# Second-layer gates turned one unit before their item, fewer of them spread by TensorE, and small jobs around the norms moved

### What does this kernel compute?

```python
x = x + 0.5 * L0_ffn(layernorm(x))   # 8 experts of 512, top 2, squared relu, and a shared expert
x = x + L0_attn(layernorm(x))        # 16 heads of 64, window 64
x = x + 0.5 * L0_ffn(layernorm(x))
x = x + 0.5 * L1_ffn(layernorm(x))   # 64 experts of 64, top 8, silu, and a shared expert
x = x + L1_attn(layernorm(x))        # 16 heads of 8, 4 groups of keys, window 64, biases
x = x + 0.5 * L1_ffn(layernorm(x))

# L0_ffn: gates are the two largest softmax values over their sum
# L1_ffn:
aff = xf @ centroids.T
_, idx = top_k(aff + expert_biases, 8)
w = sigmoid(take(aff, idx)); w = w / (w.sum() + 1e-8)      # cw: w at idx, else 0
y = sum_e cw[:, e] * (silu(xf @ W_up[e]) @ W_down[e]) + silu(xf @ Ws_up) @ Ws_down
```

### Which lines change?

- TensorE spreads units 1 to 3 in three of the four F1 items and 1 to 6 in item (5, 0); the rest goes by DMA.
- In front of an F1 item that follows an expert item, the gates are turned and copied in the last unit of the item in front (in the last but one of F0), not in unit 0. Within F1 the gates' computation begins one unit later.
- Within F1, the next norm is turned, split and routed one unit later. Before the items that follow attention, the norm's statistics, its root and the norm itself are made one step earlier.
- The attention's last output is added to x after its last product (unit 2 of F1), one unit earlier than before.
- The first expert pair after attention A0 is scaled and turned at the end of the attention; at the kernel's start VectorE instead of GpSimd scales its first half.
- The start has more warming products (`keep_warm`).

```diff
--- before.py
+++ after.py
@@ -48,11 +48,11 @@
 EPS = 1e-5
 LAST_Y = 5
 Y_UNITS = {"F0": (0, 0, 0), "F1": (1, 2)}
+Y_ADD = {"F0": 1, "F1": 2}
 MASKED = -1e30
 PIECE = 768
-BY_PE = 6
+BY_PE = {(3, 0): 3, (3, 1): 3, (5, 0): 6, (5, 1): 3}
 SPREAD_BUFS = 7
-SPREAD_UNITS = range(BY_PE + 1, NU1)
 CPP = PIECE // 256
 STAGES = 4
 UP0 = (256, 512, 768, 768, 768, 768, 768)
@@ -112,6 +112,19 @@
 
         engine = TAKES[g][self.role]
         return self.sems[engine], sum(t.get(self.role) == engine for t in TAKES[:g + 1])
+
+
+def gates_so_far(ph, it):
+
+    return sum(n for item, n in BY_PE.items() if item < (ph, it))
+
+
+def spread_units(ph, it):
+
+    return range(BY_PE[ph, it] + 1, NU1)
+
+
+SPREAD_ORDER = [(item, c) for item in BY_PE for c in spread_units(*item)]
 
 
 def following(ph, it):
@@ -193,7 +206,7 @@
     (9, "QK", 0, 1), (10, "QK", 1, 1), (12, "QK", 2, 1), (13, "QK", 3, 1), (14, "V", 0, 1), (15, "V", 1, 1)])
 A1 = Attention("A1", 4, DH1, 2, 10, 6, [
     (0, "QK", 2, 0), (3, "QK", 3, 0), (8, "QK", 0, 1), (9, "V", 0, 1), (12, "QK", 1, 1), (15, "V", 1, 1)],
-    early=(10, 12, 13, 14), add_step=2)
+    early=(11, 12, 13, 14), add_step=2)
 ATTENTION = {"A0": A0, "A1": A1}
 BANKS = {kind: a.banks() for kind, a in ATTENTION.items()}
 SUM_LAG = 2
@@ -205,24 +218,25 @@
 PR = 8
 
 
-ACC_OUT, TURN_ACC, X_ADD, XN, XT_LO = LAG - 1, LAG, LAG, LAG + 2, LAG + 4
-RSTD, TURN_XN, XT_HI = {"F0": LAG + 1, "F1": LAG}, {"F0": LAG + 4, "F1": LAG + 3}, {"F0": LAG + 4, "F1": LAG + 3}
-ROUTE = {"F0": LAG + 6, "F1": LAG + 5}
+ACC_OUT, TURN_ACC, X_ADD, XN = LAG - 1, LAG, LAG, LAG + 2
+RSTD, TURN_XN, XT_HI = {"F0": LAG + 1, "F1": LAG}, {"F0": LAG + 4, "F1": LAG + 4}, {"F0": LAG + 4, "F1": LAG + 4}
+XT_LO = {"F0": LAG + 4, "F1": LAG + 5}
+ROUTE = {"F0": LAG + 6, "F1": LAG + 6}
 
 TURN_XE = {0: 0, 3: 1, 6: 2, 10: 3}
 GATED_X = ((0, 0), (1, 1), (3, 2), (7, 3))
 
-A_STATS, A_RSTD, A_XN, A_XT, A_ROUTE = 13, 13, 15, 16, 17
+A_STATS, A_RSTD, A_XN, A_XT, A_ROUTE = 12, 12, 14, 16, 17
 A_UPS = {"A0": (18, 20), "A1": (18, 20, 21)}
 A_ACTS = (20, 22)
 
 
-GATE_ACT = {("F0", "F0"): 12, ("F0", "F1"): 12, ("F1", "F1"): 11, ("A0", "F0"): 18, ("A1", "F1"): 17}
+GATE_ACT = {("F0", "F0"): 12, ("F0", "F1"): 12, ("F1", "F1"): 12, ("A0", "F0"): 18, ("A1", "F1"): 17}
 GATE_SQRT = {("F0", "F0"): 13, ("A0", "F0"): 19}
 GATE_DVE = {
     ("F0", "F0"): {11: (1, 2), 12: (3, 4, 5), 13: (6, 7, 8), 14: (9,)},
     ("F0", "F1"): {11: (1, 2), 12: (3, 4), 13: (5, 6, 7, 8), 14: (9, 10, 11), 15: (12, 13, 14, 15)},
-    ("F1", "F1"): {11: (1, 2, 3), 12: (4, 5, 6, 7), 13: (8, 9, 10, 11), 14: (12, 13, 14, 15)},
+    ("F1", "F1"): {12: (1, 2, 3), 13: (4, 5, 6, 7), 14: (8, 9, 10, 11), 15: (12, 13, 14, 15)},
     ("A0", "F0"): {17: (1, 2), 18: (3, 4, 5), 19: (6, 7, 8), 20: (9,)},
     ("A1", "F1"): {17: (1, 2, 3, 4), 18: (5, 6, 7, 8), 19: (9, 10, 11), 20: (12, 13, 14, 15)},
 }
@@ -409,11 +423,11 @@
 
         def gate_bank(ph, it, c):
 
-            return GATES[(BY_PE * it + c - 1 + (2 if ph == LAST else 0)) % 3]
+            return GATES[(gates_so_far(ph, it) + c - 1) % 3]
 
         def spread_unit(ph, it, c):
 
-            return (sum(kind == "F1" for kind in PHASES[:ph]) * BATCHES + it) * len(SPREAD_UNITS) + c - SPREAD_UNITS[0]
+            return SPREAD_ORDER.index(((ph, it), c))
 
 
         dma_ident = sem("dma_ident")
@@ -428,6 +442,7 @@
 
         consts_made = sem("consts_made")
         warm_made = sem("warm_made")
+        xe_first = sem("xe_first")
         router_split = sem("router_split")
         w_hi = sem("w_hi")
         w_hi_by_act = sem("w_hi_by_act")
@@ -467,7 +482,7 @@
         xe_turned = Signal(sem("xe_turned"), F0=PAIRS)
         xe_hi = Signal(sem("xe_hi"), F0=PAIRS)
         xe_lo = Signal(sem("xe_lo"), F0=PAIRS)
-        cb_done = Signal(sem("cb_done"), F1=BY_PE)
+        cb_done = sem("cb_done")
 
 
         heads = dict(A0=HEADS, A1=HEADS)
@@ -553,9 +568,8 @@
 
         def unit_of_spread(n):
 
-            i, c = divmod(n, len(SPREAD_UNITS))
-            ph = [q for q, kind in enumerate(PHASES) if kind == "F1"][i // BATCHES]
-            return slot(ph, i % BATCHES, SPREAD_UNITS[c])
+            item, c = SPREAD_ORDER[n]
+            return slot(*item, c)
 
         block = ctx.enter_context(nc.Block())
 
@@ -617,16 +631,17 @@
                         dma_spread[n % SPREAD_BUFS], 16)
 
             rows_out(3, 0)
-            spread_in(3, 0, SPREAD_UNITS[:4])
+            sp.wait_ge(up_done.sem, up_done.at(3, 0, 0))
+            spread_in(3, 0, spread_units(3, 0)[:4])
             sp.wait_ge(down_done.sem, down_done.at(3, 0, 0))
             sp.dma_start(wo1[:], wo1_in.rearrange("(c p) d -> p c d", p=P)).then_inc(dma_a1, 16)
             sp.dma_start(bqk1[:], bqk1_in[:, 0:8]).then_inc(dma_a1, 16)
             sp.dma_start(less_hi[:], bqk1_in[:, 8:10]).then_inc(dma_a1, 16)
             sp.dma_start(brow1[:], brow1_in).then_inc(dma_a1, 16)
-            spread_in(3, 0, SPREAD_UNITS[4:])
+            spread_in(3, 0, spread_units(3, 0)[4:])
             for ph, it in ((3, 1), (5, 0), (5, 1)):
                 rows_out(ph, it)
-                spread_in(ph, it, SPREAD_UNITS)
+                spread_in(ph, it, spread_units(ph, it))
             for b in range(BATCHES):
 
                 sp.wait_ge(x_added.sem, x_added.at(LAST, b, 1))
@@ -665,7 +680,9 @@
 
             def gated_x(ph, it, q):
 
-                if q == 0:
+                if (ph, it, q) == (0, 0, 0):
+                    return
+                if q == 0 or (ph, it, q) == (0, 0, 1):
                     pool.wait_ge(gate_dve.sem, gate_dve.at(ph, it, gate_dve.per["F0"]))
 
                 if xe_turned.past(ph, it, q - 1):
@@ -859,8 +876,6 @@
                 for c in range(NU0):
                     if ph == 0 or it or c >= len(A_ACTS):
                         act_of(ph, it, c, ACT.Relu)
-                    if (ph, it, c) == (2, 0, 0):
-                        gated_x(ph, it, 0)
                     if c in TURN_XE and (ph, it, c) != (0, 0, 0):
                         xe_hi_of(ph, it, TURN_XE[c])
                     square_of(ph, it, c)
@@ -872,14 +887,18 @@
                         if (ph, item, q) != (0, 0, 0) and (item, q) != (0, 0):
                             gated_x(ph, item, q)
                     prepare(ph, it, c)
+                    if (ph, it, c) == (2, 1, NU0 - 2):
+                        cwt_of(ph + 1, 0)
                 tail(ph, it)
 
             def f1_item(ph, it):
                 for c in range(NU1):
                     if is_ffn(preceding(ph, it)) or c >= len(A_ACTS):
                         act_of(ph, it, c, ACT.Silu)
-                    if c == (0 if is_ffn(preceding(ph, it)) else 1):
+                    if c == 1 and not is_ffn(preceding(ph, it)):
                         cwt_of(ph, it)
+                    if c == NU1 - 1 and is_ffn(following(ph, it)):
+                        cwt_of(*following(ph, it))
                     if c >= 1 and c - 1 not in WHOLE:
                         hi_of(ph, it, c - 1)
                     prepare(ph, it, c)
@@ -970,6 +989,8 @@
                     out_of = late(u, O_LAG, ph, it)
                     if out_of and (out_of[1] + 1) % a.group == 0:
                         o_out(ph, a, out_of[0], out_of[1] // a.group)
+                    if (ph, it, u) == (1, 1, HEADS + O_LAG - 1):
+                        gated_x(ph + 1, 0, 0)
                     if it and u in A_ACTS:
                         act_of(*nxt, A_ACTS.index(u), ACT.Relu if a is A0 else ACT.Silu)
                     if u == (a.xt_step if it == 0 else A_XT):
@@ -1058,6 +1079,9 @@
                     dve.wait_ge(gate_exp.sem, gate_exp.at(ph, it, 1))
                 elif k == 9:
                     dve.wait_ge(gate_sqrt.sem, gate_sqrt.at(ph, it, 1))
+
+                    if xe_turned.past(ph, 0, 0):
+                        dve.wait_ge(xe_turned.sem, xe_turned.at(ph, 0, 0))
                 if step.past(ph, it, k - 1):
                     dve.wait_ge(step.sem, step.at(ph, it, k - 1))
                 lg = bank[MISC][:, 0:BT * 2 * E0].rearrange("p (t s e) -> p t e s", t=BT, s=2)
@@ -1162,7 +1186,7 @@
             def prepare(ph, it, c):
 
                 prv, nxt = preceding(ph, it), following(ph, it)
-                if c == Y_UNITS[PHASES[ph]][-1] + 1 and prv and not is_ffn(prv):
+                if c == Y_ADD[PHASES[ph]] and prv and not is_ffn(prv):
                     y_of(prv[0], ATTENTION[PHASES[prv[0]]], 1)
                 if c == X_ADD and is_ffn(prv):
                     x_add(*prv, MISC)
@@ -1173,7 +1197,7 @@
                         stats_of(*nxt, 2)
                     if c == XN:
                         xn_of(*nxt)
-                    if c == XT_LO:
+                    if c == XT_LO[PHASES[ph]]:
                         xt_lo_of(*nxt, MISC)
                     gates_of(ph, nxt, c)
 
@@ -1206,12 +1230,12 @@
                         dve.wait_ge(*lo_made.at(before))
                 if c == 0:
```

(37 more changed lines are left out.)

### What does the profiler show before the change?

The page is one execution under the profiler, slowest core; times in us unless marked ns, Lnnn a source line. Parts: engine busy times, 40 slices in busy tenths (PEclk is TensorE's granted clock), DMA queues, the critical chain, the costliest instruction groups (busy, mean ns, idle before and its releaser), DMA issues.

```text
span 391.7 us, 7831 instructions; the slowest of 8 cores (389.0 to 391.7 us)
## 1 busy us (share of the span) xinstructions
PE 367.4 (94%) x2612; PEld 316.7 (81%) x2612; DVE 218.3 (56%) x775; ACT 270.3 (69%) x667; POOL 109.0 (28%) x217
## 2 busy tenths in 40 slices
PE   7899999999999888999999899899799989799996
PEld 5799989976777578998999899898476657799995
DVE  4443142056565734343563986944978765876852
ACT  2697887577876548888887566544879776665641
POOL 2722130024434433361300400210757650100100
PEclk9999999999999999999999999999799989999999
DMA  6992013000000000342043643420000000720620
GB/s 166 310 247 79 0 52 110 2 2 2 1 3 2 1 2 14 109 122 81 22 89 95 161 82 87 116 74 3 0 3 2 2 1 8 190 80 11 186 95 13
DMA packets 16666, 25.69 MB, mean 66 GB/s; under 512 B 2193, under 2 KB 7826, under 8 KB 16626
## 3 DMA queue, kind: packets, MB, share of 16 engines
q1 hardware_dynamic: 16626, 25.19, 23.8%
HBM read 24.66 MB, written 0.52 MB: 64 GB/s over the span
## 4 chain that ended last, share of the span: by engine, by line
PE 77%; DVE 10%; ACT 5%; issue 5%; POOL 2%; DMA 1%; DVEq 0%; ACTq 0%; POOLq 0%
PE bank L1460 15%; PE bank L1340 11%; PE bank L1341 10%; PE bank L1342 10%; PE bank L1462 8%; PE bank L1690 4%; PE bank L1713 4%; PE bank L1656 3%; PE bank L1679 2%; DVE masked L1244 2%; DVE h_f L1215 2%; PE bank L1392 2%; PE bank L1681 2%; DVE xn L1029 2%; ACT probs L911 2%
## 5 line engine op out<-in xcount | busy, mean ns | idle before, releaser
L812 ACT ACTIVATE r_f<-bank 128x512 f32<-128x512 f32 (+1 forms) x140 | 81.9, 587 | 39.0 <-PE bank L1342 37.2
L1460 PE MATMUL bank<-h,w0d 128*128 128x256 f32 x288 | 74.2, 380 | 0.4 <-ACT acc_sb L762 0.4
L911 ACT ACTIVATE probs<-masked,negmax 128x128 f32<-128x128 f32 (+1 forms) x128 | 53.5, 421 | 19.4 <-DVE negmax L1244 18.9
L735 POOL TENSOR_SCALAR probs<-probs,rsums 128x128 f32<-128x128 f32 (+1 forms) x128 | 50.7, 410 | 44.2 <-DVE rsums L1258 43.9
L1244 DVE CUSTOM_DVE_ANT_0 masked<-bank,consts 128x128 f32<-128x128 f32 (+1 forms) x128 | 36.0, 319 | 48.4 <-PE bank L1681 47.7
L1460 PEld LDWEIGHTS bank<-h,w0d 128*128 128x128 f32 x288 | 49.4, 190 | 4.6 <-ACT h L820 0.7
L1340 PE MATMUL bank<-xehi,w0hi 128*128 128x256 f32 x128 | 46.0, 359 | 1.4 <-DVE xelo L1152 1.4
L820 ACT ACTIVATE h<-r_f 128x512 f32<-128x512 f32 x72 | 45.4, 632 | 1.8
L659 POOL TENSOR_TENSOR rstd<-var,nhalf 128x2 f32<-128x2 f32 x12 | 10.5, 872 | 125.2 <-DVE var L1024 125.1
L1340 PE MATMUL bank<-xthi,w1hi 128*128 128x256 f32 x132 | 43.9, 332 | 0.0
L1341 PE MATMUL bank<-xtlo,w1hi 128*128 128x256 f32 x132 | 37.2, 282 | 0.0
(11 more groups left out here) (161 smaller groups left out, 862.3 us busy)
## 6 DMA issues: line engine op xcount, KB each, us to landing
spread<-rows SPq DMA_DIRECT2D x40, 256.0 KB, 4.9
stage<-in_w SPq DMA_DIRECT2D x16, 384.0 KB, 3.9
w0d<-in_w0d SPq DMA_DIRECT2D x6, 384.0 KB, 8.7
stage<-in_wqkv SPq DMA_DIRECT2D x4, 384.0 KB, 10.6
w1d<-in_w SPq DMA_DIRECT2D x9, 128.0 KB, 4.1
wout<-in_wout SPq DMA_DIRECT2D x1, 512.0 KB, 8.4
sel<-in_sel SPq DMA_DIRECT2D x1, 384.0 KB, 10.0
stage<-in_wa SPq DMA_DIRECT2D x1, 384.0 KB, 4.5
```

Of the source, the lines that this page charges most:

```text
L735: ins = nc.gpsimd.tensor_scalar(p, p, rsums[:, u % PR, t:t + 1], 1.0, ALU.mult, ALU.mult)
L812: nc.scalar.activation(r_f[:, g % RR, 0:n], bank[g % UPB][:, 0:n], func).then_inc(act_made.by(g), 1)
L911: ins = nc.scalar.activation(dst, src, ACT.Exp, bias=negmax[:, u % PR, t:t + 1], scale=-1.0, accum_out=sums[:, u % PR, t:t + 1])
L1460: mm = nc.tensor.matmul(acc_of(it), w0d[:, ch, :], h0[:, s % RING, cols], start=start, stop=stop)
```

### What were the times without the change?

| | before |
|---|---|
| time, median of 3 runs | 393.74 us (393.47 to 393.79) |
| the profiled execution: its own time / span of its slowest core | 393.52 us / 391.7 us |
| spans of the eight cores | 389.0 to 391.7 us |
| mean granted TensorE clock of the cores | 0.978 to 0.996 |
| TensorE busy (products) | 367.4 us (94%), 2612 products |
| VectorE, ScalarE, GpSimd busy | 218.3 us (56%), 270.3 us (69%), 109.0 us (28%) |
| chain that ended last | PE 77%, DVE 10%, ACT 5%, issue 5%, POOL 2%, DMA 1% |
| spreads by DMA | 40 of 256 KB, 4.9 us from issue to landing |

### What was predicted before the run?

TensorE, 94% busy, was taken to set the end. The terms 2.1 + 3.7 + 1.1 + 0.6 + 1.0 - 1.5 - 1.0 = 6.0 us gave 387.7 us, between 384.5 and 391.5 us.

### Faster or slower?

Change in run time: -0.72%.

The changed kernel took 390.68, 390.98 and 391.10 us; two further runs (405.83 and 406.84 us), in which two cores had a mean granted clock of 0.924 against 0.98 to 1.00 of the others, are left out. Against the kernel before the ratio is 0.9928, with an interval of 0.9909 to 0.9948: 2.8 us faster. 6.0 us had been forecast (387.7 us, 384.5 to 391.5).

A forecast was written before the change was run, and what follows sets the result against it.

The forecast's parts named there:

- Waits for the norm within F1: Three second-layer items: turning the norm a unit later removes waits of about 1.2 us each; 3.7 us counted with both attentions.
- New waits for the gates: F1 items: gates needed in the last unit of the item in front, computed one unit later; 1.5 us lost.
- Waits for the norm behind the attentions: After both attentions: norm made a step earlier removes waits of about 1.2 us each; within the 3.7 us counted.
- this risk: VectorE and GpSimd must fit the norm between other work, so 3.7 us counted of some 5.8 us.
- Fewer spreading products: Second-layer items: TensorE spreads gates of 15 units instead of 24; nine pairs of 0.23 us save 2.1 us.
- First expert pair after attention: After attention: of the 1.4 us wait 0.6 us saved, as TensorE waits a little for ScalarE's scaled tokens instead.
- The attention's addition: Spreading in the second layer: the 1.1 us in which it waited for the attention's addition goes.
- The start: Kernel's start: VectorE scales the first expert pair and more warming products keep TensorE busy; 1.0 us saved.
- The idea that TensorE reaches its full clock earlier: Kernel's start: warming products run at half clock; if it rises earlier, the first pair's 1.06 us turn halves.
- Late copies: Units VectorE multiplies from DMA'd copies: copies that arrive late cost 1.0 us.

### Why was the prediction half wrong?

The main cause of the measured outcome (2.8 us faster, where 6.0 us was forecast) is that one block of the change gave back much of what the others won: the gates of the second item of each F1 (second-layer expert phase) were turned a unit earlier while they were computed a unit later, and TensorE waited 3.0 us for them. With that turning put back alone the waits fell to 0.5 us and the kernel took 388.5 us, 2.5 us less than the changed kernel. Of the gain that remained, the start is about half: put alone into the kernel before, it made it 1.3 us faster (ratio 0.9967, 0.9955 to 0.9980).

Step by step:

- **Waits for the norm within F1** (part of 3.7 us forecast as saved): they fell as forecast, from three of 1.0 to 1.5 us, 3.7 us in all, to one of 0.36 us (one of 0.60 us for the low part in front of routing came in, and one of 0.50 us for a norm inside attention A1). But with the gates turned in the last unit this is an exchange: with norms and gates a unit earlier again, the waits for the norm were back (4.5 us in all against 0.9) and those for the gates gone (0.3 against 3.0), and the kernel took 391.05 us, the same. Where the gates had their unit back, the saving counted: from the end of A1 to the output turned in item (5, 1) that kernel gained 2.2 us on the kernel before, and the one with norms and gates a unit earlier gained 1.0 us (the attention's addition is in both).
- **New waits for the gates** (forecast 1.5 us): this step failed by size. The trace shows 3.0 us in two places, and undoing them gave 2.5 us. The trace of before would have told part of it: VectorE's last gate operation began at 234.93 us and took 0.30 us, and TensorE stood at the place of the new turning at 234.80 us, so it had to wait even without the computation's own delay. That operation had little chance to come sooner: in the changed kernel VectorE idles only 1.3 us in the 15 us from the norm to that operation, 1.09 us of it behind ScalarE's second load of a function table (1.28 us each).
- **Waits for the norm behind the attentions** (the other part of the 3.7 us): this step failed. The two waits of 1.05 us went, yet nothing was gained: with the norm put back to its old steps the kernel was, if anything, faster, by 0.8 us by the ratios (whose intervals overlap) and 1.2 us by the medians. VectorE and GpSimd serve the heads in those steps; at the end of attention A0 TensorE waited 1.05 us longer for masked scores and 0.38 us longer for normed probabilities, and at the end of A1 the waits grew from 1.67 to 2.25 us. The forecast named this risk and still counted a gain.
- **Fewer spreading products** (forecast 2.1 us): this step was sized too high; it took TensorE to be the limit throughout. With all 24 units spread by TensorE again the kernel was 0.7 us slower (391.67 us, intervals overlapping). In its trace 0.8 us of the nine pairs of products is done where TensorE waits for ScalarE's copy of the output otherwise (1.3 us of such waits against 0.5), and the other 1.3 us show in the expert phases.
- **First expert pair after attention** (forecast 0.6 us saved): this step failed, and nothing was saved. With the pair turned behind the attention again the kernel took 390.45 us, 0.5 us less (intervals overlapping), and the traces show 0.2 us between the two at that place. The forecast reckoned the wait for ScalarE's scaled tokens as small; it was 1.35 us in place of one of 0.81 us, with all output products behind it, and the later wait shrank only by 0.3 us.
- **The attention's addition** (forecast 1.1 us): right, as far as the traces show; no run undoes it alone. The wait of 1.1 us is gone. In the kernel with norms and gates within F1 at their earlier units, where no later norm can have helped, the turning of the norm in item (5, 0) came 2.42 us ahead of the kernel before, after 1.41 us at the end of A1: 1.0 us.
- **The start** (forecast 1.0 us): right, 1.3 us, without a run that parts VectorE's scaling from the warming products. The idea that TensorE reaches its full clock earlier held: twelve warming products took 1.48 us where six took 1.50 us, and the turning of the pair 0.63 us where it took 1.06 us. The Trainium skill, in "TensorE: Matmul & The Clock Gate", Part 1, says that the array's clock has two levels and that a busy array is given the upper one; the trace agrees, with 0.12 us for one of the twelve warming products and 0.25 us for one of the six.
- **Late copies** (forecast -1.0 us): they didn't come. VectorE waited for no copy, though 49 instead of 40 were fetched.

Put together: start +1.3, spreading +0.7, addition +1.0, attention norms -0.8, expert pair -0.5, gate waits -2.5; the rest to 2.8 us, 3.6 us, falls to the norms within F1 before the gate waits are taken off. That last number is a remainder, not a measurement (the waits for these norms and their low part fell by 2.8 us), and the parts need not add up. Of the single runs only those of the gates' turning and of the start stand clear of the noise.

### What carries over to other kernels?

A job moved earlier on the busiest engine needs its input earlier too: before moving it, look up in the trace when its last producer ends, and whether that producer's engine has idle time to be earlier. A wait that one engine shows in front of a small job is worth its length only if the engine that makes the input can make it earlier out of idle time; where that engine serves others in between, the wait comes back in front of them. Undo such bundled moves one at a time: here one part, undone alone, turned out as a loss of 2.5 us, and two more brought no gain (0.5 and 0.8 us faster without them, not clear of the noise).

### What did the hardware show unexpectedly?

In every kernel TensorE's granted clock falls to half for a short stretch at the beginning of attention A1, and how long it stays there differs from core to core in one and the same run. In the changed kernel, two cores, clock in the column after POOL's busy time (from, to, length, busy time of each engine with its count, PEclk, DMA share, GB/s); core 6 first, then core 4:

```profile
276.00:280.00 4.00, 1.61 (x12) 0.94 (x11) 4.00 (x20) 3.06 (x13) 3.19 (x7) 0.99 0.00 0
280.00:283.00 3.00, 2.99 (x17) 1.80 (x17) 2.66 (x14) 2.39 (x10) 1.86 (x4) 0.50 0.00 0
283.00:286.00 3.00, 3.00 (x16) 2.58 (x14) 1.77 (x11) 1.38 (x6) 1.28 (x4) 0.50 0.00 0
```

```profile
280.00:283.00 3.00, 3.00 (x18) 1.64 (x17) 2.59 (x13) 2.40 (x10) 1.86 (x4) 0.53 0.00 0
283.00:286.00 3.00, 3.00 (x26) 2.37 (x25) 1.62 (x11) 2.50 (x11) 1.89 (x5) 0.90 0.00 0
```

0.50 is the lower level, 1.2 GHz. Just before, TensorE of core 6 was busy 1.61 us in 4.00, with a wait of 1.75 us for masked scores and one of 0.50 us for a norm. Core 6 stays at half clock through 286 us, core 4 is back near full; core 6 is 0.2 us behind core 4 at 278 us and 1.75 us behind at 290 us, and their spans are 389.3 and 387.3 us. The kernel before with only the new start shows it too: from the end of the first F1 to the end of A1 its profiled execution gained 1.05 us on the kernel before, with the same code. The time is that of the slowest core, so a difference under 1 us between two kernels can be this.
